# Turning and weighing the direct tiles in TensorE's early gaps of a graph layer on eight cores

## The chip, the cores and the metric

The kernel runs on all 8 cores of one Trainium2 chip. The metric is the device time of one execution in microseconds, which is that of the slowest core. Each core has TensorE (matmul, PE in the profile), VectorE (DVE), ScalarE (ACT), GpSimd (POOL), SyncE (SP) and 16 DMA engines. The cores exchange nothing: each computes 512 rows of the output from its own inputs.

## The reference

Row normalization, ReLU and one graph layer with self-loops, symmetric degree scaling, bias, a leaky ReLU and a residual:

```python
def ref(x, adj, weightr, weightd, bias):          # inside: h = relu(layernorm(x))
    A = adj + eye(4096)
    deg = A.sum(axis=1)
    dinv = where(deg > 0, rsqrt(deg), 0.0)
    A = A * dinv[:, None] * dinv[None, :]
    hw = concatenate([h[:2048] @ weightr, h[2048:] @ weightd], axis=0)
    return x + leaky_relu(A @ hw + bias, 0.01)
```

x is 4096 x 256, adj is a 4096 x 4096 matrix of zeros and ones with few ones, denser at low row numbers. All is float32.

## The kernel before

A core owns 512 nodes (4 tiles of 128, the own tiles). The other 3584 nodes are 28 tiles; tiles 0 to 13 belong to the first half (weightd), 14 to 27 to the second (weightr). The core has the adjacency columns between all nodes and its own in `adjT`, brought by seven 1 MB transfers from SP's queue. A node with no edge to an own node is not needed, so the rows of x and adj are gathered by index: VectorE finds the needed rows (`find_needed`), POOL issues one indirect DMA per tile into a ring of six slots. The gather of tile t waits until ScalarE (`act_summed`) and VectorE (`dve_taken`) have both done tile t - 6.

Per tile, ScalarE sums 2176 of the 4096 adjacency columns (L331) and VectorE the others (L484), which gives the row degrees; VectorE also normalizes the x row (`take_tile`). For each pair of tiles VectorE inverts (`invert_pair`, ends L520), ScalarE takes a root (L344), VectorE makes the scale (`scales_of_pair`, ends L540), and ScalarE scales the two rows (`scale_pair`, L352), which releases TensorE. TensorE multiplies the scaled rows with `adjT` into z (`add_tile`, L755: 4 matmuls of 512 columns per tile), one z of two banks per half. The own tiles are added to z by `add_own` (L808), tiles 0 and 1 of them to the first z and 2 and 3 to the second. VectorE takes a z out of PSUM with `take_z`, and `weigh_first` and `weigh_second` multiply it by the weights into y.

Tiles 4, 12, 20 and 24 are steered: their needed rows are gathered into other lanes to even out the load of the DMA engines (`steer`, `list_rows`), so their degrees must be turned back by TensorE with one-column matmuls (`turn_degree`, L787 to L791) before VectorE reads them (`read_degree`, L477). The pair that holds such a tile waits for this.

The last four tiles, 24 to 27 (`DIRECT`), go another way, so that little is left to do when their degrees are known: their x rows are in SBUF from the start, TensorE transposes them (`turn_direct`, L833, 4 matmuls), ScalarE copies the result out (`copy_turned`, L359), TensorE multiplies by the weights (`weigh_direct`, L843, 4 matmuls), ScalarE copies that out (`copy_weighed`, L363), and at the end VectorE scales the 256 columns (`scale_direct`, ends L593) and TensorE adds them to y (`add_direct`, L852). Turning uses the bank `deg_ps`, weighing `list_ps`.

Every engine runs its own list in order, written out by hand in loops over the tile number t. On TensorE `turn_degree(1)` comes before tile 10, `turn_degree(2)` before tile 20, own adds after tiles 4, 6, 16 and 18, turns and weighs after tiles 4, 6, 8, 10 and 12, `weigh_first` after tile 15. On ScalarE the copies come after its sums 10, 12, 14, 16 and 18. On VectorE `take_z(0)` comes after tile 16. The last tile comes in three parts of columns (L317, `sum_last`).

Of the kernel before, what the change touches and what calls it, by code (L numbers as in the profile page):

```python
# [18 lines left out]
N, C = 4096, 256  # L19
# [3 lines left out]
OWN_TILES = OWN // P  # L23
# [30 lines left out]
SCALE_OWN_AT = 6  # L54
DINV_ROW_AT = 9
SPREAD_AFTER = 3
OWN_ADDS_AFTER = (4, 6, 16, 18)
TURN_AFTER = 4
TAKE_FIRST_AT = 16
WEIGH_FIRST_AFTER = 15  # L60
SCALE_COLUMNS_AT = 17
EPS = 1e-5
# [8 lines left out]
LIST_AT = {2: 2, 7: 3}  # L71
COUNT_AT = {2: 3}
PE_STEER_AFTER = (1, 3, 6)
TURN_STEERED_BEFORE = (2, 10, 20)


def engine_of(partition):
# [3 lines left out]
def build_program():  # L81
# [15 lines left out]
    with ExitStack() as ctx:  # L97
# [145 lines left out]

        load_row, rank_row = y_ps[:, 0, 0:P], y_ps[:, 0, P:2 * P]
        load_lane, engine_row = y_ps[:, 0, 2 * P:2 * P + 1], y_ps[:, 0, 3 * P:4 * P]
        turned_block = deg_ps[:, 0:C]
        weighed_block = list_ps[:, 0:C]

        block = ctx.enter_context(nc.Block())

# [70 lines left out]
        @block.scalar  # L321
        def _(act):
            act.wait_ge(consts_ready, 1)
            nc.scalar.activation(warm[:], ones[:, 0:1], ACT.Sqrt).then_inc(act_step, 1)
            for s in (0, 1, 2):
                nc.scalar.activation(slots[:, s, :], ones[:, 0:1].broadcast_to([P, ROW]), ACT.Copy,  # L326
                                     scale=0.0).then_inc(slot_cleared[s], 1)

            def sum_columns(t, a, b, at):
                cols = columns(t, a, b)  # L330
                nc.scalar.activation(cols, cols, ACT.Copy, accum_out=sum_act[:, at:at + 1]).then_inc(act_summed, 1)  # L331

            def sum_tile(t):
                act.wait_ge(got[t % RING], arrived(t))
                sum_columns(t, 0, ACT_COLS if t < DIRECT[0] else DIRECT_ACT_COLS, t)

            def sum_last(n):
                act.wait_ge(got_last[n], 16)
                a = LAST_PARTS[n][0]
                sum_columns(LAST, a, a + LAST_ACT[n], LAST + n)  # L340

            def take_roots(count, t0, t1):
                act.wait_ge(inverse_ready, count)
                nc.scalar.activation(root[:, t0:t1], inverse[:, t0:t1], ACT.Sqrt).then_inc(rooted, 1)  # L344

            def take_pair_roots(u):
                take_roots(u + 1, 2 * u, 2 * u + 2)

            def scale_pair(u):
                act.wait_ge(c_ready, u + 1)  # L350
                for t in (2 * u, 2 * u + 1):
                    nc.scalar.activation(row_of(t), row_of(t), ACT.Copy, scale=c[:, t:t + 1]).then_inc(g_ready, 1)  # L352

            def direct_roots(n):
                take_roots(PAIRS + n + 1, DIRECT[n], DIRECT[n] + 1)

            def copy_turned(n):
                act.wait_ge(relu_turn_made, n + 1)
                nc.scalar.copy(relu_turned[:], turned_block).then_inc(relu_turned_ready, 1)  # L359

            def copy_weighed(n):
                act.wait_ge(weighed, n + 1)
                nc.scalar.copy(direct[:, n, :], weighed_block).then_inc(weighed_copied, 1)  # L363

            for t in range(DIRECT[0]):
                sum_tile(t)
                v = t // 2
                if t % 2 == 0:
                    if 0 <= v - 2 < LAGGING:
                        scale_pair(v - 2)  # L370
                else:
                    if 0 <= v - 1 <= LAGGING:
                        take_pair_roots(v - 1)
                    if v - 1 == LAGGING:
                        scale_pair(LAGGING)
                    if v > LAGGING:
                        take_pair_roots(v)
                        scale_pair(v)
                if t == DEG_ROW_AT:
                    act.wait_ge(colsum_made, 1)  # L380
                    nc.scalar.copy(deg_row[:], colsum_ps).then_inc(deg_row_ready, 1)
                if t == OWN_ROOT_AT:
                    act.wait_ge(own_inverse_ready, 1)
                    nc.scalar.activation(own_root[:], own_inv[:], ACT.Sqrt).then_inc(own_rooted, 1)
                if t == DINV_ROW_AT:
                    act.wait_ge(dinv_row_made, 1)
                    nc.scalar.copy(dinv_row[:], list_ps[:]).then_inc(dinv_row_ready, 1)
                n, odd = divmod(t - TURN_AFTER - 6, 2)
                if not odd and 0 <= n - 1 < len(DIRECT):
                    copy_weighed(n - 1)  # L390
                if not odd and 0 <= n < len(DIRECT):
                    copy_turned(n)

            sum_tile(DIRECT[0])
            direct_roots(0)
            sum_tile(DIRECT[1])
            direct_roots(1)
            sum_tile(DIRECT[2])
            sum_last(0)
            direct_roots(2)  # L400
            sum_last(1)
            sum_last(2)
            direct_roots(3)

            for b in range(OWN_TILES):
                act.wait_ge(y_made, b + 1)
                nc.scalar.copy(y_sb[:, b, :], y_block(b)).then_inc(y_copied, 1)

        @block.vector
        def _(dve):  # L410
# [165 lines left out]
            def invert_direct(t):  # L576
                one = slice(t, t + 1)
                step(nc.vector.scalar_tensor_tensor(out=product[:, one], in0=degree[:, one], scalar=FLOOR,
                                                    in1=spread[:, one], op0=ALU.max, op1=ALU.mult))
                nc.vector.reciprocal(inverse[:, one], product[:, one]).then_inc(inverse_ready, 1)  # L580
                mark(nc.vector.tensor_scalar(kept[:, 0:1], degree[:, one], FLOOR, 1.5, ALU.is_gt, ALU.mult))
                mark(nc.vector.tensor_scalar(kept[:, 1:2], degree[:, one], FLOOR, -0.5, ALU.is_gt, ALU.mult))
# [13 lines left out]
            def sum_last(n):  # L596
                dve.wait_ge(got_last[n], 16)
                a, b = LAST_PARTS[n]
                sum_columns(LAST, a + LAST_ACT[n], b, LAST + n)
# [120 lines left out]
            sum_direct(DIRECT[2])  # L720
            add_direct_sums(DIRECT[2])
            invert_direct(DIRECT[2])
            sum_last(0)
            scale_direct(2)
            add_direct_sums(LAST)
            sum_last(1)
            add_last_sums(1)
# [15 lines left out]
        def _(pe):  # L743
# [6 lines left out]
            def add_tile(t):  # L750
                pe.wait_ge(g_ready, t + 1)
                half = t // HALF
                first, last = t % HALF == 0, t in (HALF - 1, DIRECT[0] - 1)
                for k in range(KC):
                    ins = pe.matmul(z_ps[:, half, k, :], row_of(t)[:, k * P:(k + 1) * P], adjT[:, t, :],  # L755
                                    start=first, stop=last)
                    if t == DIRECT[0] - 1:
                        ins.then_inc(second_made, 1)
                if t != DIRECT[0] - 1:
                    ins.then_inc(tile_added, 1)  # L760
# [32 lines left out]
            def turn_own_degrees():  # L793
                pe.wait_ge(deg_row_ready, 1)
                for o in range(OWN_TILES):
                    ins = pe.matmul(deg_ps[:, o:o + 1], deg_row[:, o * P:(o + 1) * P], ones[0:1, 0:1],
                                    start=True, stop=True)
                ins.then_inc(deg_turned, 1)
# [5 lines left out]

            def add_own(o):
                pe.wait_ge(own_ready, o + 1)
                for k in range(KC):
                    pe.matmul(z_ps[:, o // OWN_HALF, k, :], g_own[:, o, k * P:(k + 1) * P], adjT[:, OTHERS + o, :],  # L808
                              start=False, stop=False)

            def weigh_block(half, b, k):
                return pe.matmul(y_block(b), z_sb[:, k, b * P:(b + 1) * P], w_sb[:, half, k, :], start=False,  # L812
# [46 lines left out]
            for k in range(OTHER_CHUNKS):  # L859
# [5 lines left out]
                if k in PE_STEER_AFTER:  # L865
                    steer(PE_STEER_AFTER.index(k))
            ins.then_inc(colsum_made, 1)
            turn_own_degrees()
            steer(3)

            for t in range(DIRECT[0]):
                if t in TURN_STEERED_BEFORE:
                    turn_degree(TURN_STEERED_BEFORE.index(t))
                if t == DIRECT[0] - 1:
                    turn_degree(3)
                add_tile(t)
                if t == SPREAD_AFTER:
                    spread_dinv()
                if t in OWN_ADDS_AFTER:
                    add_own(OWN_ADDS_AFTER.index(t))  # L880
                n, odd = divmod(t - TURN_AFTER, 2)
                if not odd and 0 <= n - 1 < len(DIRECT):
                    weigh_direct(n - 1)
                if not odd and 0 <= n < len(DIRECT):
                    turn_direct(n)
                if t == WEIGH_FIRST_AFTER:
                    weigh_first()
            add_direct(0)
# [67 lines left out]
```

## Time and profile before

| | us |
|---|---|
| median of 3 runs | 160.41 |
| lowest and highest | 159.57, 160.51 |
| profiled execution | 158.31 |
| span of its cores | 153.2 to 156.2 |
| slowest core read here | core 5, 156.2 |

Times are of the slowest core. The span goes from the first to the last instruction of a core. The profile names engines PE (matmul), PEld (weight load), DVE, ACT, POOL; L755 is line 755 of the kernel. A row of a timeline gives start, busy time, engine, line, operation, operands, how many, and in brackets the idle time before it with what ended it. The granted clock is 1.00 at 2.4 GHz and 0.50 at 1.2 GHz.

### The profile page before, as it was taken

How to read it: one execution, taken by the hardware profiler on the slowest of the kernel's cores; microseconds unless marked ns; L12 is line 12 of the kernel's file. 1: busy time of each engine (PE TensorE's matmuls, PEld its weight loads, DVE VectorE, ACT ScalarE, POOL GpSimd, SP SyncE). 2: the span in 40 equal slices, each digit the busy share in tenths (PEclk: the TensorE clock that was granted, in tenths of full speed). 3: DMA queues.
4: the chain of work that ended last, by engine and by line, in shares of the span. 5: the costliest groups of instructions: out<-in, count | busy, mean ns of one | idle time of the engine just before them, and what ended most of it. 6: DMA issues, size and time to landing. Idle time of an engine off the chain costs nothing.

```text
span 156.2 us, 1452 instructions; the slowest of 8 cores (153.2 to 156.2 us)
## 1 busy us (share of the span) xinstructions
PE 118.0 (76%) x344; PEld 53.9 (34%) x344; DVE 115.2 (74%) x415; ACT 87.2 (56%) x120; POOL 47.3 (30%) x51
## 2 busy tenths in 40 slices
PE   1000699999996619972999999599999949699850
PEld 1000112312112513521456556244654513458630
DVE  2459788599997999499999648448987086398863
ACT  4997000000373699664997993932968067757330
POOL 7996000374022244402276422012142700000000
PEclk9999999999999755899699999999999996999999
DMA  4999999999999999999999999999999999961003
GB/s 131 244 294 306 344 342 342 336 340 323 334 348 339 348 330 348 328 335 336 338 272 323 321 334 352 318 370 344 315 348 347 336 332 348 326 249 47 2 0 134
DMA packets 6138, 46.09 MB, mean 295 GB/s; under 512 B 2228, under 2 KB 2229, under 8 KB 3054
## 3 DMA queue, kind: packets, MB, share of 16 engines
q0 software_dynamic: 4256, 35.13, 66.6%
q1 hardware_dynamic: 1874, 10.88, 21.8%
q8 instruction: 2, 0.03, 0.1%
q14 instruction: 6, 0.05, 0.1%
HBM read 71.83 MB, written 0.52 MB: 463 GB/s over the span
## 4 chain that ended last, share of the span: by engine, by line
PE 43%; DMA 22%; DVE 16%; ACT 12%; issue 3%; SPq 1%; POOL 0%; DVEq 0%; POOLq 0%
PE z_ps L755 21%; DMA slots<-table,fetch 13%; DMA adjT<-columns 9%; PE deg_ps L746 8%; ACT slots L331 8%; PE z_ps L808 5%; DVE slots L484 3%; ACT g L352 2%; PE list_ps L843 2%; PE z_ps L812 1%; PE y_ps L812 1%; DVE own_rows L737 1%; ACT direct L352 1%; DVE own_rows L740 1%; PE deg_ps L833 1%
## 5 line engine op out<-in xcount | busy, mean ns | idle before, releaser
L331 ACT ACTIVATE slots<-slots 128x2176 f32<-128x2176 f32 (+3 forms) x30 | 56.4, 1881 | 33.4 <-DMA slots<-table,fetch 33.4
L755 PE MATMUL z_ps<-adjT,g 128*128 128x512 f32 x84 | 42.3, 644 | 4.6 <-ACT g L352 4.6
L308 POOL DMA_INDIRECT slots<-table,fetch x21 | 24.5, 1168 | 64.8 <-DVE spread L494 24.8
L746 PE MATMUL deg_ps<-adjT,ones 128*1 128x512 f32 x64 | 30.7, 639 | 12.7 <-DMA adjT<-columns 12.7
L484 DVE SCALAR_TENSOR_TENSOR slots<-slots 128x960 f32<-128x960 f32 (+3 forms) x26 | 27.9, 1072 | 0.1
L755 PEld LDWEIGHTS z_ps<-adjT,g 128*128 128x128 f32 x84 | 16.7, 208 | 23.4 <-issue 17.4
L746 PEld LDWEIGHTS deg_ps<-adjT,ones 128*1 128x1 f32 x64 | 5.4, 88 | 35.6 <-issue 22.5
L424 DVE TENSOR_REDUCE most<-adjT 128x4 f32<-128x2048 f32 x7 | 15.9, 2278 | 1.2 <-DMA adjT<-columns 1.2
L344 ACT ACTIVATE root<-inverse 128x2 f32<-128x2 f32 (+1 forms) x16 | 3.1, 197 | 17.6 <-DVE inverse L520 12.0
L755 PE MATMUL z_ps<-adjT,direct 128*128 128x512 f32 x12 | 8.1, 812 | 6.2 <-ACT direct L352 6.2
L326 ACT ACTIVATE slots<-ones 128x4352 f32<-128x4352 f32 x3 | 11.3, 3813 | 0.0
L292 POOL MEMSET slots<- 128x4352 f32 x3 | 11.0, 3717 | 0.0
L352 ACT ACTIVATE g<-g,c 128x256 f32<-128x256 f32 x21 | 9.6, 497 | 2.5 <-DVE c L540 2.5
L509 DVE BATCH_NORM_STATS2 stats<-slots 128x6 f32<-128x256 f32 x21 | 8.8, 420 | 1.0 <-DMA slots<-table,fetch 1.0
L490 DVE TENSOR_SCALAR g<-slots,meanvar 128x256 f32<-128x256 f32 x21 | 7.4, 353 | 0.7
L808 PE MATMUL z_ps<-adjT,own_rows 128*128 128x512 f32 x16 | 7.8, 613 | 0.0
L312 POOL DMA_INDIRECT slots<-adj_rows,fetch_listed x4 | 4.5, 1126 | 6.1 <-ACT slots L331 3.7
L660 DVE TENSOR_TENSOR z_sb<-z_ps,dinv_row 128x512 f32<-128x512 f32 x4 | 2.6, 683 | 4.5 <-PE z_ps L755 4.5
L852 PE MATMUL y_ps<-direct,adjT 128*128 128x256 f32 x16 | 4.3, 393 | 2.0 <-DVE direct L593 2.0
L755 PEld LDWEIGHTS z_ps<-adjT,direct 128*128 128x128 f32 x12 | 2.5, 222 | 9.4 <-ACT direct L352 7.1
L331 ACT ACTIVATION_READ_ACCUMULATOR slots<-slots 128x1 f32 x30 | 5.7, 189 | 0.0
L843 PE MATMUL list_ps<-w_sb,relu_turned 128*128 128x256 f32 x16 | 4.2, 384 | 1.9 <-ACT relu_turned L359 1.9
(134 smaller groups left out, 148.9 us busy)
## 6 DMA issues: line engine op xcount, KB each, us to landing
adjT<-columns SPq DMA_DIRECT2D x7, 1024.0 KB, 20.7
adjT<-own_columns SPq DMA_DIRECT2D x1, 1024.0 KB, 11.4
direct<-x_direct SPq DMA_DIRECT2D x1, 896.0 KB, 8.2
xs<-x_own SPq DMA_DIRECT2D x1, 512.0 KB, 4.9
w_sb<-weights SPq DMA_DIRECT2D x1, 512.0 KB
out<-own_rows SPq DMA_DIRECT2D x2, 256.0 KB, 2.1
slots<-table,fetch POOLq DMA_INDIRECT x21, 15.7
slots<-adj_rows,fetch_listed POOLq DMA_INDIRECT x4, 17.4
```

The lines of the kernel that those rows point to most:

```text
L292: nc.gpsimd.memset(slots[:, s, :], 0.0).then_inc(slot_cleared[s], 1)
L308: nc.gpsimd.indirect_dma_start(out=slots[:, t % RING, :], out_offset=None, in_=table[:, :], in_offset=at, bounds_check=len(TABLE_TILES) * ...
L326: nc.scalar.activation(slots[:, s, :], ones[:, 0:1].broadcast_to([P, ROW]), ACT.Copy, scale=0.0).then_inc(slot_cleared[s], 1)
L331: nc.scalar.activation(cols, cols, ACT.Copy, accum_out=sum_act[:, at:at + 1]).then_inc(act_summed, 1)
L352: nc.scalar.activation(row_of(t), row_of(t), ACT.Copy, scale=c[:, t:t + 1]).then_inc(g_ready, 1)
L424: step(nc.vector.tensor_reduce(most[:, s], adjT[:, s, :], AX_X, ALU.max, apply_absolute_value=True))
L484: return mark(nc.vector.scalar_tensor_tensor(out=left, in0=left, scalar=0.0, in1=right, op0=ALU.add, op1=ALU.add, accum_out=sum_dve[:, at: ...
L490: return nc.vector.tensor_scalar(g[:, t % BUFS, :], x_rows(t), meanvar[:, t, 0:1], 0.0, ALU.subtract, ALU.max)
L509: read = mark(nc.vector.bn_stats(stats[:, t, :], x_rows(t)))
L746: ins = pe.matmul(colsum_ps, ones[:, 0:1], adjT[:, t, :], start=(first and t == t0), stop=(last and t == t1 - 1))
L755: ins = pe.matmul(z_ps[:, half, k, :], row_of(t)[:, k * P:(k + 1) * P], adjT[:, t, :], start=first, stop=last)
L808: pe.matmul(z_ps[:, o // OWN_HALF, k, :], g_own[:, o, k * P:(k + 1) * P], adjT[:, OTHERS + o, :], start=False, stop=False)
```

## The change

The direct tiles are turned and weighed in the two banks of the second z (`z_ps[:, 1, 0]` and `z_ps[:, 1, 1]`) in place of `deg_ps` and `list_ps`. On TensorE the first turn comes right after the column sums, weighs 0 and 1 and turns 1 and 2 before tile 0, weigh 2 and turn 3 after tile 1, weigh 3 after tile 3. On ScalarE the copies follow its sums 2 to 6. `turn_degree` moves to before tiles 0, 8, 19 and 23, the own adds to after tiles 3, 3, 7 and 9, the taking of the first z to VectorE's tile 17. Own tile 2 is now the first to write the second z and waits until all weighed tiles are copied out. In the tail the scaling of direct tile 2 (tile 26) comes before the first part of the last tile, on ScalarE and on VectorE.

```diff
@@ -54,9 +54,9 @@
 SCALE_OWN_AT = 6
 DINV_ROW_AT = 9
 SPREAD_AFTER = 3
-OWN_ADDS_AFTER = (4, 6, 16, 18)
-TURN_AFTER = 4
-TAKE_FIRST_AT = 16
+OWN_ADDS_AFTER = (3, 3, 7, 9)
+COPY_TURNED_FROM = 2
+TAKE_FIRST_AT = 17
 WEIGH_FIRST_AFTER = 15
 SCALE_COLUMNS_AT = 17
 EPS = 1e-5
@@ -71,7 +71,7 @@
 LIST_AT = {2: 2, 7: 3}
 COUNT_AT = {2: 3}
 PE_STEER_AFTER = (1, 3, 6)
-TURN_STEERED_BEFORE = (2, 10, 20)
+TURN_STEERED_BEFORE = (0, 8, 19, 23)
 
 
 def engine_of(partition):
@@ -243,8 +243,8 @@
 
         load_row, rank_row = y_ps[:, 0, 0:P], y_ps[:, 0, P:2 * P]
         load_lane, engine_row = y_ps[:, 0, 2 * P:2 * P + 1], y_ps[:, 0, 3 * P:4 * P]
-        turned_block = deg_ps[:, 0:C]
-        weighed_block = list_ps[:, 0:C]
+        turned_block = z_ps[:, 1, 0, 0:C]
+        weighed_block = z_ps[:, 1, 1, 0:C]
 
         block = ctx.enter_context(nc.Block())
 
@@ -385,10 +385,10 @@
                 if t == DINV_ROW_AT:
                     act.wait_ge(dinv_row_made, 1)
                     nc.scalar.copy(dinv_row[:], list_ps[:]).then_inc(dinv_row_ready, 1)
-                n, odd = divmod(t - TURN_AFTER - 6, 2)
-                if not odd and 0 <= n - 1 < len(DIRECT):
+                n = t - COPY_TURNED_FROM
+                if 0 <= n - 1 < len(DIRECT):
                     copy_weighed(n - 1)
-                if not odd and 0 <= n < len(DIRECT):
+                if 0 <= n < len(DIRECT):
                     copy_turned(n)
 
             sum_tile(DIRECT[0])
@@ -396,8 +396,8 @@
             sum_tile(DIRECT[1])
             direct_roots(1)
             sum_tile(DIRECT[2])
+            direct_roots(2)
             sum_last(0)
-            direct_roots(2)
             sum_last(1)
             sum_last(2)
             direct_roots(3)
@@ -720,8 +720,8 @@
             sum_direct(DIRECT[2])
             add_direct_sums(DIRECT[2])
             invert_direct(DIRECT[2])
+            scale_direct(2)
             sum_last(0)
-            scale_direct(2)
             add_direct_sums(LAST)
             sum_last(1)
             add_last_sums(1)
@@ -750,7 +750,7 @@
             def add_tile(t):
                 pe.wait_ge(g_ready, t + 1)
                 half = t // HALF
-                first, last = t % HALF == 0, t in (HALF - 1, DIRECT[0] - 1)
+                first, last = t == 0, t in (HALF - 1, DIRECT[0] - 1)
                 for k in range(KC):
                     ins = pe.matmul(z_ps[:, half, k, :], row_of(t)[:, k * P:(k + 1) * P], adjT[:, t, :],
                                     start=first, stop=last)
@@ -804,9 +804,11 @@
 
             def add_own(o):
                 pe.wait_ge(own_ready, o + 1)
+                if o == OWN_HALF:
+                    pe.wait_ge(weighed_copied, len(DIRECT))
                 for k in range(KC):
                     pe.matmul(z_ps[:, o // OWN_HALF, k, :], g_own[:, o, k * P:(k + 1) * P], adjT[:, OTHERS + o, :],
-                              start=False, stop=False)
+                              start=(o == OWN_HALF), stop=False)
 
             def weigh_block(half, b, k):
                 return pe.matmul(y_block(b), z_sb[:, k, b * P:(b + 1) * P], w_sb[:, half, k, :], start=False,
@@ -865,24 +867,26 @@
                 if k in PE_STEER_AFTER:
                     steer(PE_STEER_AFTER.index(k))
             ins.then_inc(colsum_made, 1)
+            turn_direct(0)
             turn_own_degrees()
             steer(3)
+            for n in range(2):
+                weigh_direct(n)
+                turn_direct(n + 1)
 
             for t in range(DIRECT[0]):
                 if t in TURN_STEERED_BEFORE:
                     turn_degree(TURN_STEERED_BEFORE.index(t))
-                if t == DIRECT[0] - 1:
-                    turn_degree(3)
                 add_tile(t)
+                if t == 1:
+                    weigh_direct(2)
+                    turn_direct(3)
                 if t == SPREAD_AFTER:
+                    weigh_direct(3)
                     spread_dinv()
-                if t in OWN_ADDS_AFTER:
-                    add_own(OWN_ADDS_AFTER.index(t))
-                n, odd = divmod(t - TURN_AFTER, 2)
-                if not odd and 0 <= n - 1 < len(DIRECT):
-                    weigh_direct(n - 1)
-                if not odd and 0 <= n < len(DIRECT):
-                    turn_direct(n)
+                for o in range(OWN_TILES):
+                    if t == OWN_ADDS_AFTER[o]:
+                        add_own(o)
                 if t == WEIGH_FIRST_AFTER:
                     weigh_first()
             add_direct(0)
```

## Rows read from the trace of the kernel before

**Rows 1.** Cores: span and mean granted clock, the slowest one read here.

```profile
core 5: 156.2 us, clock 0.933
```

**Rows 2.** Page: clock and DMA tenths, 40 slices of 3.9 us; gather queue.

```profile
PEclk9999999999999755899699999999999996999999
DMA  4999999999999999999999999999999999961003
...
q0 software_dynamic: 4256, 35.13, 66.6%
```

**Rows 3.** Windows: busy us, PEclk, DMA share, GB/s; cores 5, 7, 0.

```profile
28.00:68.00 40.00, 32.78 (x97) 12.73 (x97) 32.49 (x125) 20.97 (x27) 14.46 (x13) 0.83 1.00 335
68.00:80.00 12.00, 8.14 (x18) 3.43 (x17) 11.36 (x48) 7.30 (x13) 3.85 (x3) 0.86 0.84 278
80.00:136.00 56.00, 50.36 (x148) 25.68 (x146) 36.80 (x135) 37.74 (x59) 15.77 (x14) 0.97 1.00 335
...
68.00:80.00 12.00, 8.13 (x19) 3.58 (x18) 11.29 (x49) 7.96 (x12) 4.07 (x4) 0.86 0.80 256
...
68.00:80.00 12.00, 8.14 (x19) 3.66 (x18) 11.29 (x49) 8.64 (x14) 4.09 (x4) 0.86 0.99 339
```

**Rows 4.** Timeline of POOL, core 5: gathers of tiles 12, 13, 14 and 26.

```profile
63.61 0.99 POOL L312 DMA_INDIRECT slots<-adj_rows,fetch_listed  x1 [0.54 <-issue]
71.60 0.99 POOL L308 DMA_INDIRECT slots<-table,fetch  x1 [7.00 <-DVE spread L494]
75.31 0.99 POOL L308 DMA_INDIRECT slots<-table,fetch  x1 [2.72 <-issue]
...
119.36 0.99 POOL L312 DMA_INDIRECT slots<-adj_rows,fetch  x1 [3.55 <-ACT slots L331]
```

**Rows 5.** Timeline of DVE, core 5: degrees of tiles 4 and 20 read.

```profile
64.97 0.22 DVE L477 TENSOR_SCALAR degree<-y_ps,inv_number 128x1 f32<-128x1 f32 x1 [2.00 <-PE y_ps L791]
...
124.92 0.22 DVE L477 TENSOR_SCALAR degree<-deg_ps,inv_number 128x1 f32<-128x1 f32 x1 [4.24 <-PE deg_ps L791]
```

**Rows 6.** Timeline of PE, core 5: steer, tiles, a weigh and a turn.

```profile
54.62 0.27 PE L778 MATMUL y_ps<-before,need 128*128 128x128 bf16 x1
57.79 6.50 PE L755 MATMUL z_ps<-adjT,g 128*128 128x512 f32 x8 [2.90 <-ACT g L352]
...
73.11 3.24 PE L755 MATMUL z_ps<-adjT,direct 128*128 128x512 f32 x4 [3.86 <-ACT direct L352]
...
83.95 1.03 PE L843 MATMUL list_ps<-w_sb,relu_turned 128*128 128x256 f32 x4
84.81 0.61 PE L833 MATMUL deg_ps<-ident,direct 128*128 128x128 f32 x4
85.25 3.60 PE L755 MATMUL z_ps<-adjT,g 128*128 128x512 f32 x8
...
127.15 2.67 PE L755 MATMUL z_ps<-adjT,direct 128*128 128x512 f32 x4 [2.34 <-ACT direct L352]
```

**Rows 7.** Line L312 at 119.3 to 119.5 us: tile 26's gather, issue to landing.

```profile
DMA to landing us min/median/max: 19.8/19.8/19.8
```

**Rows 8.** Timeline of ACT, core 5: sums 4, 6, 7, 26, scales, a copy.

```profile
55.25 2.00 ACT L331 ACTIVATE slots<-slots 128x2176 f32<-128x2176 f32 x1
57.25 0.89 ACT L352 ACTIVATE g<-g,c 128x256 f32<-128x256 f32 x2
...
60.24 2.00 ACT L331 ACTIVATE slots<-slots 128x2176 f32<-128x2176 f32 x1
...
63.03 2.00 ACT L331 ACTIVATE slots<-slots 128x2176 f32<-128x2176 f32 x1
...
72.55 0.51 ACT L352 ACTIVATE direct<-direct,c 128x256 f32<-128x256 f32 x1 [4.54 <-DVE c L540]
...
90.88 0.37 ACT L359 COPY relu_turned<-deg_ps 128x256 f32<-128x256 f32 x1
...
141.54 2.00 ACT L331 ACTIVATE slots<-slots 128x2176 f32<-128x2176 f32 x1
```

## The prediction

> **What bounds the kernel now.** The table of cores comes first: core 5 is among the slowest, 156.2 us [rows 1]. All working below is on core 5, whose profiled execution took 158.31 us, so 2.1 us lie around the span. That execution is 2.1 us under the median of the runs shown, 160.41; differences are added to both.
>
> Then the page's slices. The DMA engines are full from the second slice on and fall off after 140 us [rows 2]. By stage, core 5 moves 335 GB/s at a DMA share of 1.00 from 28 to 68 us and again from 80 to 136; between them, from 68 to 80, only 278 GB/s at 0.84 [rows 3]. That dip is 16% of 12 us, 1.9 us of transfer time lost. Core 7 has the same dip (0.80), core 0 none (0.99) [rows 3]. So from the first gather to 140 us the gathered rows are the bound, and an engine matters only where it makes a gather start too late, or in the tail.
>
> Why the dip: a gather is issued when ScalarE and VectorE have both summed the tile six earlier. POOL sent tile 12's at 63.61 and then sat 7.00 us until VectorE had taken tile 7 [rows 4]. VectorE was late there because it had waited 2.00 us for TensorE's turned degree of tile 4 [rows 5], which stands behind tiles 0 and 1 at a low clock (8 matmuls 6.50 us; 8 of the same took 3.60 later) [rows 6].
>
> The tail: tile 26's gather left at 119.36 and took 19.8 us, so it landed at 139.2; ScalarE began its sum at 141.54 [rows 4, 7, 8]. ScalarE and VectorE are 2.3 us behind the data there, because TensorE, busy for 50.4 of the 56 us from 80 to 136 [rows 3], hands the turned degree of tile 20 over late: VectorE waits 4.24 us for it [rows 5]. Those 2.3 us are all that faster compute can win in the tail.
>
> **The change part by part.** (1) The degree of tile 4 is turned before tile 0. It needs ScalarE's sum of tile 4. VectorE's 2.00 us wait goes; alone it would be worth up to the dip's 1.9 us.
>
> (2) The four direct tiles (turn: 4 matmuls and a copy; weigh: 4 matmuls and a copy) leave the full stretch, where from start to start of the rows they take TensorE 0.44 + 0.86 each, 5.2 us in all [rows 6]. Own adds 0 and 1, of the shape of a tile's matmuls (8 in 3.4 us), move into the gap behind tile 3, 3.86 us long [rows 6]. So the degrees of tiles 12 and 20 come earlier and the tail's 2.3 us can be won. The first z at 17 lets VectorE take tile 17 before it waits for TensorE.
>
> (3) The copies move on ScalarE from its tiles 10 to 18 to its tiles 2 to 6, and have no cover there. ScalarE runs in order: behind a copy that waits stands the next tile's sum, behind that the slot, behind that POOL's next gather. Followed on core 5, a sum being 2.0 us and a copy 0.3 [rows 8]:
>
> After sum 3 the copies need weigh 0 and turn 1, which come after the last steer matmul (54.62 + 0.27 = 54.9) [rows 6]. No turn or weigh in the trace runs at half clock. Bounds: the rows at full clock, 1.3 us, and twice that, 2.6. I take 2.6, since the slices from 54.7 to 62.5 us read 5 tenths [rows 2]. So turn 1 ends at 57.5 and sum 4 starts at 57.9 in place of 55.25.
>
> After sum 4, two scales (0.8) and two copies (0.5): sum 5 starts at 61.2 and ends at 63.2. TensorE has weighed 1 and turned 2 from 58.0 to 60.7.
>
> After sum 5 the copies need weigh 2 and turn 3, which stand behind degree 4, tile 0 and tile 1. From 60.7: 0.6 for the degree (64.29 to 64.97 before, with the handover [rows 5, 6]), 3.4, 1.3, so 66.0; copies and handovers 0.6. Sum 6 starts at 66.6 in place of 60.24, 6.4 later.
>
> After sum 6 (68.6) ScalarE scales tiles 2 and 3 and then waits for weigh 3, which stands behind both: first scale 69.0, + 3.4 + 0.9 = 73.3, copy 73.7. Sum 7 starts at 73.7 in place of 63.03 and ends at 75.7.
>
> Before, ScalarE sat idle for 4.54 us up to 72.55 [rows 8], so part of this is slack that it had; the rest is loss. Tile 13's gather leaves 0.9 us after sum 7 (as before after VectorE's), at 76.6 against 71.60: 5.0 later. VectorE needs ScalarE's root of pair 4, 5 before it takes tile 8: root 75.9, scales 0.5, tile 8 taken 2.0 later, so tile 14's gather leaves at 79.3 against 75.31 [rows 4]: 4.0 later. Tile 12's leaves 0.9 after sum 6, at 69.5 against 63.61, when the engines have run nearly dry. The gathers behind follow tile 14's. Since the dip shows that nothing is queued at that place on core 5, what tile 14's is late stays to the end: 4.0 us. Bounds: 0 with a queue as on core 0, 5.0 if tile 13's lateness counts in full.
>
> (4) TensorE is then idle from 66.0 to 69.0. Does its clock fall? Behind 2.34 us idle at 127.15, the 4 matmuls of a tile took 2.67 us, where 8 take 3.60 [rows 6], so it fell there. If it falls before tiles 2 and 3, they and weigh 3 take up to 1.6 us more, as far as the low spell of some 3 us goes (one slice of 6 tenths near 76 us and one near 131 [rows 2]). Bounds 0 and 1.6; I take 0.8, since the fall may come too late.
>
> A sentence of its own for a page: the Trainium skill (TensorE: Matmul & The Clock Gate, The HAM clock gate) has it that the engine is throttled by default and that activity releases it. By that rule the work put into the early gap raises the clock sooner; weigh 0 and turn 1 would take 1.3 and not 2.6, with no fall before tile 2, and the sum would be 2.1 lower.
>
> (5) The tail: scale_direct(2) moves ahead of the last tile's first part on both engines. ScalarE's root no longer hides behind VectorE's sum: 0.2 us, too small for the bounds above. Own adds 2 and 3, degree 20 one tile sooner and `start` on another matmul cost nothing: the gathers bring 35.13 MB for 28 tiles [rows 2], at 335 GB/s a tile every 3.7 us, and TensorE needs 1.7 for one. If that cover were gone, the own adds would cost their 3.4.
>
> **Sum:** 4.0 + 0.8 of late gathers, less 2.3 won in the tail: 2.5 us. 158.31 + 2.5 = 160.8 for an execution like the profiled one, 160.41 + 2.5 = 162.9 for the median.
>
> **The rivals.** *Faster: the queue covers ScalarE's waits.* Core 0 shows no dip [rows 3]: it has rows in flight through POOL's pause. If the slowest cores lose under 0.7 us of transfer time, the tail decides: 160.41 - 2.3 = 158.1. It decides from a delay of the last landing under 0.7 us. Against it: cores 5 and 7 starve already with tile 13's gather at 71.6. The skill (Perfetto Trace Analysis, Optimization Strategies) says to keep the matmul engine going and to clear what leaves it idle; by that rule this rival is the likeliest, and the trace bears it out only as far as VectorE waits for TensorE at tiles 4 and 20.
>
> *Within 1%: the clock is up.* Weigh 0 and turn 1 at full clock, no fall before tile 2: 4.0 - 1.3 = 2.7 late, net 0.4, 160.8. For it: TensorE has work from before 54.6 us on with short breaks. Against: the slices at 5. A wait that only moves from VectorE to ScalarE, with nothing gained or lost, gives 160.4 and belongs here.
>
> *Slower still: the tail is not won.* The first z is taken a tile later behind rows that are late, weigh_first follows it, and degree 20 is late again: nothing comes off the 4.8, 165.2.
>
> **How the numbers follow.** Measurements of this kernel tell about 1% (1.6 us) from no change. My forecast, late gathers with a net of 1.6 to 4: 0.45. Clock up, or terms that cancel: 0.28. Queue covers: 0.19. Tail not won: 0.08. So slower 0.53, same 0.28, faster 0.19. The range runs from just above the faster case, 158.4, to the last, 165.4; my case alone spans 162.0 to 164.5.
>
> **What the profile would show.** Right: ScalarE idle at the copies L359 and L363, 2 us after sum 3, 2 to 3 after sum 5, 4 after sum 6; tile 13's gather at 75 to 78 us; a DMA share under 0.7 from 68 to 80; ScalarE's sum of tile 26 within 0.5 us of its landing; no wait of VectorE at L477 for tile 4. Wrong: tile 13's gather before 73, a dip no deeper than before, or the last gathers landing under 1 us later. Then the forecast falls.

## The result, and the profile after

| | before | after |
|---|---|---|
| median, four runs each on one chip | 160.12 | 168.12 |
| lowest and highest | 159.57, 160.51 | 167.08, 168.31 |
| profiled execution | 158.31 | 168.18 |
| spans of the cores | 153.2 to 156.2 | 156.5 to 166.2 |
| span of core 5 | 156.2 | 165.1 |

The changed kernel takes 1.049 of the time before (95% interval 1.043 to 1.055): 8.0 us slower. Predicted were 2.5 us slower, 162.9, in a range up to 165.4. The sign is right, the size three times too small, and the time lies outside the range. Ratios, here and below, compare only executions in which no half of the chip ran longer than the other at a lower clock, so a ratio can differ from the quotient of two medians.

In the changed kernel's profile the turn stands at L835, the weigh at L845, the own add at L810, weigh_first at L814 and L821, `add_direct` at L854.

From the page of the changed kernel (its slowest core, 0, 166.2 us; 40 slices of 4.2 us, rows as in [rows 2]; then the gather queue, and the group of the copies out of a weigh with the idle time before them):

```profile
PEclk9999999999996599659999999995555999759999
DMA  4999999999999999882389999999999999930003
...
q0 software_dynamic: 4256, 34.66, 62.3%
...
L363 ACT COPY direct<-z_ps 128x256 f32<-128x256 f32 x4 | 1.5, 367 | 10.6 <-PE z_ps L845 10.6
```

The DMA row now goes down to 2 and 3 in the two slices from 75 to 83 us. ScalarE waits 10.6 us at its four copies. And the clock row has a stretch that before did not have: four slices at 5 from 112 to 129 us.

The page in [rows 2] is core 3's, which spans 156.2 us like core 5. Core 5's own rows before show the dip (8 and 7 tenths from 70 to 78 us) and a low clock from 51 us on:

```profile
PEclk9999999999998555899699999999999996999999
DMA  5999999999999999998799999999999999960003
```

To compare like with like, core 5 again. Its windows after, columns as in [rows 3]:

```profile
28.00:68.00 40.00, 33.93 (x120) 15.67 (x118) 31.47 (x121) 18.70 (x29) 13.30 (x12) 0.91 0.98 335
68.00:80.00 12.00, 11.29 (x24) 5.17 (x25) 7.85 (x35) 6.05 (x10) 1.98 (x2) 0.86 0.59 176
80.00:100.00 20.00, 18.29 (x47) 8.03 (x46) 17.32 (x69) 17.96 (x28) 10.10 (x8) 1.00 0.92 286
100.00:120.00 20.00, 15.40 (x34) 7.56 (x32) 15.11 (x48) 12.98 (x17) 4.97 (x4) 0.74 1.00 345
```

The DMA share from 68 to 80 us is 0.59 (0.84 before), and from 80 to 100 it is 0.92: 0.41 of 12 us, 0.08 of 20 us and 0.02 of 40 us of transfer time are lost, 7.3 us, where before it was 1.9.

ScalarE on core 5, its copies and sums (start, busy, and in brackets the idle time before and its releaser):

```profile
56.44 0.37 ACT L363 COPY direct<-z_ps 128x256 f32<-128x256 f32 x1 [2.36 <-PE z_ps L845]
...
57.56 2.02 ACT L331 ACTIVATE slots<-slots 128x2176 f32<-128x2176 f32 x1
...
60.89 2.03 ACT L331 ACTIVATE slots<-slots 128x2176 f32<-128x2176 f32 x1
...
64.77 0.37 ACT L363 COPY direct<-z_ps 128x256 f32<-128x256 f32 x1 [1.58 <-PE z_ps L845]
...
65.49 2.02 ACT L331 ACTIVATE slots<-slots 128x2176 f32<-128x2176 f32 x1
...
74.34 0.37 ACT L363 COPY direct<-z_ps 128x256 f32<-128x256 f32 x1 [5.95 <-PE z_ps L845]
74.61 2.02 ACT L331 ACTIVATE slots<-slots 128x2176 f32<-128x2176 f32 x1
...
131.88 0.20 ACT L344 ACTIVATE root<-inverse 128x2 f32<-128x2 f32 x1 [7.03 <-DVE inverse L520]
...
148.87 2.00 ACT L331 ACTIVATE slots<-slots 128x2176 f32<-128x2176 f32 x1
```

The sums of tiles 4 to 7 start at 57.56, 60.89, 65.49 and 74.61; the last row is the sum of tile 26. POOL on core 5, the gathers of tiles 12, 13, 14 and 26 [rows 4]:

```profile
68.54 0.99 POOL L312 DMA_INDIRECT slots<-adj_rows,fetch_listed  x1 [2.60 <-ACT slots L331]
77.60 0.99 POOL L308 DMA_INDIRECT slots<-table,fetch  x1 [8.07 <-ACT slots L331]
80.19 0.99 POOL L308 DMA_INDIRECT slots<-table,fetch  x1 [1.60 <-DVE spread L494]
...
121.46 0.99 POOL L312 DMA_INDIRECT slots<-adj_rows,fetch  x1 [3.60 <-ACT slots L331]
```

Tile 13's gather leaves at 77.60 after ScalarE's sum of tile 7 (71.60 before, after VectorE). TensorE on core 5, weigh 0 and turn 1, tiles 2 and 3, weigh 3, the first rows of `weigh_first`, and the last additions of the kernel:

```profile
54.38 2.02 PE L845 MATMUL z_ps<-w_sb,relu_turned 128*128 128x256 f32 x4
56.19 1.06 PE L835 MATMUL z_ps<-ident,direct 128*128 128x128 f32 x4
...
68.04 5.40 PE L755 MATMUL z_ps<-adjT,g 128*128 128x512 f32 x8 [2.86 <-ACT g L352]
73.28 1.03 PE L845 MATMUL z_ps<-w_sb,relu_turned 128*128 128x256 f32 x4
...
111.08 1.19 PE L821 MATMUL y_ps<-bias_sb,ones 1*128 1x256 f32 x2 [4.60 <-DVE z_sb L660]
112.19 2.07 PE L814 MATMUL y_ps<-w_sb,z_sb 128*128 128x256 f32 x4
...
157.44 2.04 PE L854 MATMUL y_ps<-direct,adjT 128*128 128x256 f32 x4 [2.27 <-DVE direct L593]
```

And VectorE on core 5, the degree of tile 4, the taking of the first z, and the degree of tile 20 [rows 5]:

```profile
65.87 0.22 DVE L477 TENSOR_SCALAR degree<-y_ps,inv_number 128x1 f32<-128x1 f32 x1
...
109.65 1.29 DVE L660 TENSOR_TENSOR z_sb<-z_ps,dinv_row 128x512 f32<-128x512 f32 x2
...
131.04 0.22 DVE L477 TENSOR_SCALAR degree<-deg_ps,inv_number 128x1 f32<-128x1 f32 x1 [6.00 <-PE deg_ps L791]
```

The wait for tile 4's degree is gone. The wait for tile 20's has grown from 4.24 to 6.00 us. The first z is taken at 109.65, and TensorE, idle for 4.60 us until then, runs all of `weigh_first` at half clock, from 111.08 until tile 16's matmuls start at 123.52, 12.4 us; 4 matmuls take 2.07 us, where they took 1.13 before. The row of before, and tile 16's in the changed kernel:

```profile
107.76 1.13 PE L812 MATMUL y_ps<-w_sb,z_sb 128*128 128x256 f32 x4
...
123.52 6.84 PE L755 MATMUL z_ps<-adjT,g 128*128 128x512 f32 x12
```

Core 5's 8.9 us (165.1 - 156.2) divide by rows. Tile 26's rows land at 144.4 (121.46 and 22.9 us of transfer), 5.2 after before's 139.2. ScalarE starts on them 4.5 us behind the landing, against 2.3: 2.2 more. From there to the end of the span are 16.2 us (165.1 - 148.87), against 14.7: 1.5 more, with the last `add_direct` at half clock. Of these 1.5, 0.4 go with the new order of the tail: on the cores 0, 1, 3 and 5, this stretch is 14.6 to 14.9 us in the kernel before and in every kernel below that keeps the old order, and 15.1 or more in every kernel that has the new one.

Core 0, now the slowest, went from 155.6 to 166.2 us. Its tile 26 lands at 144.0 instead of 135.4, 8.6 later; the lag behind the landing grows from 5.3 to 7.0 us, and the end by 0.2.

### The profile page after: what moved, and what is told of

Read it like the earlier page. It is cut to its first block, busy times and chain, and to the rows that moved or that the text cites. A ratio compares the mean times of both kernels' runs of the same rounds, so it can differ in the third digit from the quotient of the medians.

```text
span 166.2 us, 1453 instructions; the slowest of 8 cores (156.5 to 166.2 us)
## 1 busy us (share of the span) xinstructions
PE 127.6 (77%) x344; PEld 59.8 (36%) x344; DVE 116.7 (70%) x415; ACT 87.7 (53%) x120; POOL 46.6 (28%) x51
## 4 chain that ended last, share of the span: by engine, by line
DMA 35%; PE 29%; ACT 13%; DVE 12%; issue 7%; SPq 3%; POOL 0%; POOLq 0%; DVEq 0%
DMA slots<-table,fetch 21%; PE z_ps L755 14%; DMA adjT<-columns 14%; ACT slots L331 10%; PE z_ps L814 2%; PE y_ps L814 2%; PE z_ps L845 2%; SPq L257 2%; DVE slots L484 2%; PE y_ps L821 1%; PE z_ps L821 1%; PE deg_ps L796 1%; DVE own_rows L737 1%; DVE g L490 1%; DVE own_rows L740 1%
## 5 line engine op out<-in xcount | busy, mean ns | idle before, releaser
L755 PE MATMUL z_ps<-adjT,g 128*128 128x512 f32 x84 | 46.4, 700 | 7.4 <-ACT g L352 7.4
L746 PE MATMUL deg_ps<-adjT,ones 128*1 128x512 f32 x64 | 29.9, 625 | 12.1 <-DMA adjT<-columns 12.1
L755 PEld LDWEIGHTS z_ps<-adjT,g 128*128 128x128 f32 x84 | 18.1, 223 | 29.2 <-issue 19.8
L537 DVE TENSOR_TENSOR square<-root 128x2 f32<-128x2 f32 x12 | 1.9, 158 | 10.9 <-ACT root L344 10.9
L755 PE MATMUL z_ps<-adjT,direct 128*128 128x512 f32 x12 | 6.0, 618 | 2.3 <-ACT direct L352 2.3
L810 PE MATMUL z_ps<-adjT,own_rows 128*128 128x512 f32 x16 | 7.4, 592 | 0.0
L363 ACT COPY direct<-z_ps 128x256 f32<-128x256 f32 x4 | 1.5, 367 | 10.6 <-PE z_ps L845 10.6
L312 POOL DMA_INDIRECT slots<-adj_rows,fetch_listed x4 | 4.0, 990 | 8.8 <-DVE spread L494 5.9
L814 PE MATMUL z_ps<-w_sb,z_sb 128*128 128x256 f32 x16 | 6.2, 527 | 0.0
L814 PE MATMUL y_ps<-w_sb,z_sb 128*128 128x256 f32 x16 | 6.2, 527 | 0.0
```

The costliest lines, as they stand in the source:

```text
L746: ins = pe.matmul(colsum_ps, ones[:, 0:1], adjT[:, t, :], start=(first and t == t0), stop=(last and t == t1 - 1))
```

## The experiments

Two theories stood after this. **Gathers alone:** ScalarE's copies delay gathers 13 and 14, and all the loss follows from the transfer time lost there. **Gathers and clock:** late rows also leave TensorE idle, its clock falls, and the low clock is a second loss on top. Each kernel's ratio is to the kernel before on the same chip. Gains and losses of whole kernels are told as differences of these ratios, times 160.1 us; their intervals reach some 1 to 2 us to either side, and the changed kernel itself was not run again beside them. Spans of single cores are of one execution each, unless a range is given.

**One copy out of the way.** The changed kernel; the last copy out of a weigh moves from behind ScalarE's sum 6 to behind sum 8.

```diff
-                if 0 <= n - 1 < len(DIRECT):
+                if 0 <= n - 1 < len(DIRECT) - 1:
                     copy_weighed(n - 1)
+                if t == 8:
+                    copy_weighed(3)
```

> The changed kernel with one ScalarE instruction moved: the copy of the last weighed direct tile comes after sum 8 in place of sum 6. Theory A (ScalarE's wait for TensorE, 7.25 us at that copy, makes the gathers late): the wait goes, sum 7 starts near 69 in place of 76.5, tile 13's gather leaves near 73 in place of 79.5, and the time falls to 161 to 164 from 168.1. Theory B (the loss is made later, by the first z taken a tile later and weighed at a low clock): 167 to 168. Theory C (the early waits after sums 3 to 5 are enough): 165 to 167.

162.45 us, ratio 1.016 (1.005 to 1.026): 0.033 or 5.3 us less than the changed kernel. This copy no longer waits, and the gathers 13 and 14 of core 5 leave 4.1 and 3.0 us sooner:

```profile
73.49 0.99 POOL L308 DMA_INDIRECT slots<-table,fetch  x1 [3.13 <-ACT slots L331]
77.20 0.99 POOL L308 DMA_INDIRECT slots<-table,fetch  x1 [2.72 <-issue]
```

The DMA share from 68 to 80 us is 0.78 on core 5 in place of 0.59. So most of the loss hangs on one copy that waits. `weigh_first` still runs at half clock here (clock 0.67 from 100 to 120 us), behind 2.85 us idle, so the rest of the loss need not all be in the gathers. Its first rows on core 5:

```profile
106.97 1.19 PE L823 MATMUL y_ps<-bias_sb,ones 1*128 1x256 f32 x2 [2.85 <-DVE z_sb L662]
108.09 2.08 PE L816 MATMUL y_ps<-w_sb,z_sb 128*128 128x256 f32 x4
```

**All direct work back late.** The changed kernel with the turns, weighs and copies in their old places and banks; own adds, turned degrees, first z at 17 and tail order stay changed.

```diff
-COPY_TURNED_FROM = 2
+TURN_AFTER = 4
-        turned_block = z_ps[:, 1, 0, 0:C]
-        weighed_block = z_ps[:, 1, 1, 0:C]
+        turned_block = deg_ps[:, 0:C]
+        weighed_block = list_ps[:, 0:C]
...
-                if t == 1:
-                    weigh_direct(2)
-                    turn_direct(3)
...
+                n, odd = divmod(t - TURN_AFTER, 2)
+                if not odd and 0 <= n - 1 < len(DIRECT):
+                    weigh_direct(n - 1)
+                if not odd and 0 <= n < len(DIRECT):
+                    turn_direct(n)
```

> The changed kernel with the direct tiles turned, weighed and copied in their old places and banks; own adds after tiles 3, 3, 7, 9, degrees before 0, 8, 19, 23, first z at 17 and the new order of the tail stay. Theory A: no ScalarE wait is left early, so the time is at or under the kernel before, 157 to 160. Theory B: the first z and the own adds are still as in the changed kernel, so 165 to 168.

157.47 us in four runs, with the kernel before at 159.65. The same kernel, seven runs more:

> The second trial once more, in more rounds beside these: it gave 157.5. Expected 157 to 158.5, a ratio of 0.98 to 0.99 to the kernel before, clear of no change. If its first measurement was luck of the chip, 159 to 160.

157.23 us, ratio 0.986 (0.980 to 0.993): it beats both kernels. Core 5 of its first profile, windows, and POOL with the gathers of tiles 13 and 14:

```profile
68.00:80.00 12.00, 10.77 (x33) 5.29 (x32) 11.21 (x50) 10.27 (x15) 4.84 (x4) 1.00 0.98 330
```

```profile
68.78 0.99 POOL L308 DMA_INDIRECT slots<-table,fetch  x1 [5.03 <-DVE spread L494]
72.49 0.99 POOL L308 DMA_INDIRECT slots<-table,fetch  x1 [2.72 <-issue]
```

Moving the direct tiles early costs the whole loss and more: 1.049 against 0.986, or 10 us. With that undone, the rest of the change gains 0.014 or 2.2 us, near the 1.9 at most that the prediction had priced for the early degree: gather 13 leaves 2.8 us sooner than before, the dip is gone (0.98), and core 5's span is 152.2 us against 156.2.

**The clock before tile 2.** The changed kernel with four extra matmuls, whose results are not used, behind turn 3.

```diff
                     turn_direct(3)
+                    for _ in range(4):
+                        pe.matmul(list_ps[:], ones[:], adjT[:, 0, :], start=True, stop=True)
```

> The changed kernel with four matmuls of 512 columns into an idle bank (3.4 us at full clock, results unused) in TensorE's gap before tile 2. If the fall of the clock in that gap is what stretched tiles 2 and 3 from 3.4 to 6.7 us, they run at full clock, ScalarE's wait at the last copy falls from 7.25 to about 4 us and the time by 2 to 4 us, to 164 to 166. If the clock plays no part, tiles 2 and 3 start 0.6 us later and the time stays at 168 or a little over.

167.41 us, ratio 1.050 (1.040 to 1.061), as the changed kernel, and not the 164 to 166 expected. On core 5 tiles 2 and 3 run at full clock (8 matmuls in 3.60 us, 5.40 in the changed kernel), the copy waits 4.55 us in place of 5.95 and gather 13 leaves at 76.50, 1.1 sooner. Core 0's span goes from 166.2 to 161.5, but core 5's stays at 164.8: there TensorE is then idle for 5.20 us ahead of `weigh_first`, which runs at half clock again.

**The first z at 16.** The changed kernel with one constant back.

```diff
-TAKE_FIRST_AT = 17
+TAKE_FIRST_AT = 16
```

> The changed kernel with the first z taken at VectorE's tile 16 again. Theory B: TensorE has the first z two to three us sooner, does not idle before it, weighs it at full clock and hands the degree of tile 20 over in time: 162 to 165. Theory A: the gathers are as late as before, the time changes by at most 2 us: 166 to 168.

164.06 us, ratio 1.030 (1.022 to 1.038): 3.0 us less, and 3.8 on core 5 (161.3). Gather 13 of core 5 is as late as ever (78.88), but the first z is taken at 104.84, TensorE is not idle ahead of `weigh_first`, and `weigh_first` runs at full clock:

```profile
107.94 0.69 PE L821 MATMUL y_ps<-bias_sb,ones 1*128 1x256 f32 x2
108.56 1.13 PE L814 MATMUL y_ps<-w_sb,z_sb 128*128 128x256 f32 x4
```

Tile 20's degree is read at 125.89, without a wait.

**Both mended.** The edits of "one copy out of the way" and "the first z at 16" together.

> The changed kernel with both edits of the first two trials: the last weighed tile's copy after sum 8, the first z at tile 16. Theory now: two separate losses, late gathers (A, about 4 to 5 us) and the low clock at the first z (B, about 4 us). If they are separate, both edits together give 158.5 to 161, near the kernel before. If both edits took away the same loss, it stays at 161.5 to 164.

159.75 us, ratio 0.996 (0.989 to 1.003): no difference from before. 8.4 us are recovered, where 5.3 and 3.0 add up to 8.3: the two losses stand beside each other. It is still 0.010 or 1.6 us above the kernel with all direct work late; its gathers 12 and 13 leave at 69.16 and 73.29 us on core 5, there at 62.75 and 68.78.

**Only the clock of the first z.** The changed kernel with five extra matmuls, results not used, between tile 15 and `weigh_first`. The order and the place of z stay.

```diff
                 if t == WEIGH_FIRST_AFTER:
+                    pe.wait_ge(dinv_row_ready, 1)
+                    for _ in range(5):
+                        pe.matmul(list_ps[:], ones[:], adjT[:, 0, :], start=True, stop=True)
                     weigh_first()
```

> The changed kernel with five matmuls of 512 columns into an idle bank (4.3 us at full clock, results unused) between tile 15 and the weighing of the first z; the first z is still taken at tile 17. If the loss B is the clock, which falls while TensorE waits for the first z, weighing takes 6.8 us in place of 12.4 and the time falls by 3 to 5 us, to 163 to 165. If B is only that the first z is taken later, whatever the clock, the time stays within 1 us of 168.

166.53 us, ratio 1.041 (1.032 to 1.051): 1.2 us less than the changed kernel, within the intervals, and between the two expectations, so the whole kernel's time decides nothing here. TensorE on core 5, the extra matmuls (L893), the first rows of `weigh_first`:

```profile
106.45 4.45 PE L893 MATMUL list_ps<-adjT,ones 128*128 128x512 f32 x10
111.16 0.67 PE L821 MATMUL y_ps<-bias_sb,ones 1*128 1x256 f32 x2 [0.26 <-DVE z_sb L660]
111.76 1.13 PE L814 MATMUL y_ps<-w_sb,z_sb 128*128 128x256 f32 x4
```

On this core it is the cleanest test: the first z is taken at 109.73, as in the changed kernel (109.65), so little but the clock differs. `weigh_first` goes at full clock, tile 20's degree is read at 124.30 without a wait (131.04 with 6.00 us), and the span is 161.2 us, 3.9 less. Over four executions core 5 spans 158.2 to 164.0 us here, 159.1 to 161.3 with "the first z at 16" and 165.1 to 166.6 in the changed kernel, so most of what that edit won on this core is the clock's. The whole kernel wins less since core 3 ends last now, at 163.8: there ScalarE waits 2.96 us for rows up to 133.98 and TensorE is idle for 5.92 us ahead of tile 22, which goes at half clock. Why its rows come later than core 5's wasn't pursued.

**Both clocks.** Three extra matmuls before tile 2 and five before `weigh_first`, nothing else of the changed kernel touched.

> The changed kernel with fillers both in the gap before tile 2 (three matmuls of 512 columns) and before the weighing of the first z (five). All early and middle matmuls should run at full clock with the schedule of the changed kernel. Theory (late rows 5 us, low clock 3 to 4 us): 163.5 to 165.5. If the clock costs nothing by itself: 167 to 168.

163.35 us, ratio 1.024 (1.015 to 1.033): 4.0 us less than the changed kernel, from matmuls that compute nothing. Alone the ones before tile 2 (four there) gave nothing and the ones before `weigh_first` 1.2; since the slowest core decides, neither need show its worth before the other is there. What is left, 0.024 or 3.9 us, stands beside gathers that are still late (core 5's gather 13 at 76.25). This bears out "Gathers and clock"; the time is just under the 163.5 to 165.5 expected.

**Late gathers alone.** The kernel before; POOL holds tile 13's gather until tile 4, the fifth, has been added to z.

```diff
                     pool.wait_ge(act_summed, t - RING + 1)
+                if t == 13:
+                    pool.wait_ge(tile_added, 5)
```

> The kernel before with one wait added on POOL: the gather of tile 13 is held until tile 4 is added to z, near 77 us in place of 71, as late as in the changed kernel. Nothing else is changed. Theory A: late gathers alone cost their lateness less what the tail had in hand, 2 to 4 us, so 162 to 164. Rival: the queue of the DMA engines covers it, 160 to 161.

164.65 us, ratio 1.028 (1.017 to 1.040), 4.5 us more than before and a little over the 162 to 164 expected. Core 5, gathers of tiles 12, 13 and 14 (the lines stand two lower in this kernel):

```profile
63.63 0.99 POOL L314 DMA_INDIRECT slots<-adj_rows,fetch_listed  x1 [0.53 <-issue]
76.51 0.99 POOL L310 DMA_INDIRECT slots<-table,fetch  x1 [11.89 <-DVE spread L496]
77.77 0.99 POOL L310 DMA_INDIRECT slots<-table,fetch  x1 [0.27 <-issue]
```

Gather 13 leaves 4.9 us late and the kernel loses 4.5, with `weigh_first` at full clock (4 matmuls in 1.13 us): about what "both clocks" leaves over, 3.9. So the loss of 8.0 is about half gathers and half clock, and the theory "gathers alone" falls. The halves are rough. This kernel isn't free of the low clock (on core 5 the 12 matmuls ahead of `weigh_first` took 6.70 us, 5.31 before), and of core 5's 5.4 us only 2.7 are a later landing of tile 26 (141.9); the other 2.7 are ScalarE's lag behind it, 5.1 us in place of 2.4.

**The place of z alone.** The kernel before with the first z at 17.

> The kernel before with the first z taken at VectorE's tile 17, nothing else. If taking it later is bad only when the rows arrive late (B needs A), the time stays within 1.5 us of the kernel before. If the later place is bad in itself, 162 to 164.

160.47 us, ratio 0.995 (0.988 to 1.002). The place is harmless where the rows are on time, and costs 3.0 us where they are late ("the first z at 16").

**What wins in the good version.** "All direct work back late" with the first z at 16; and, with the first z left at 17, "All direct work back late" with the own adds back after tiles 4, 6, 16 and 18:

> The second trial (direct tiles in their old places, the rest of the change) with the first z at tile 16. Where no row is late and TensorE keeps its clock, the place of the first z should not matter much: 157 to 159, beside 157.5 with tile 17. If tile 17 is the source of the second trial's gain, 159.5 to 160.5.

> The second trial with the own adds back after tiles 4, 6, 16 and 18 too; left of the change are the earlier turned degrees, the first z at 17 and the order of the tail. Theory: the gain comes from the turned degrees, for which VectorE waited 2.0 and 4.2 us before; then 157 to 158.5. Rival: it comes from the own adds, which fill the gap behind tile 3 and leave the full stretch; then 159.5 to 160.5.

157.32 us, ratio 0.986 (0.977 to 0.995), and 157.83 us, ratio 0.982 (0.975 to 0.988). Neither edit takes the gain away, so it needs neither the place of z nor the own adds. The second kernel differs from the one before in the turned degrees, the first z at 17, which alone gave nothing that can be measured, and the order of the tail, which wasn't run by itself. Tile 20's degree is not it: in the second kernel's profile core 5 still waits 4.89 us for tile 20's degree, longer than before (4.24), but reads tile 4's at 62.80 and tile 12's at 87.23 without a wait, sends gather 13 at 69.44 and has a DMA share of 1.00 from 68 to 80 us. The gain is there by 69.44, where gather 13 leaves 2.2 us sooner than before, so tile 4's early degree is the likeliest source; it was not run by itself.

## Why the prediction came out as it did

**What bounds the kernel: right in the main.** The dip was the place where it could be made worse: holding one gather 4.9 us cost 4.5. The rows read as core 5's from the page were core 3's [rows 2]; for the clock this changes little, since core 5 shows the same 5 tenths from 54.7 to 62.5 us. Core 3 has no dip (DMA share 0.97 from 68 to 80 us) and is as slow. It fetches 35.13 MB, core 5 34.52; at 335 GB/s the 0.61 MB are 1.8 us by estimate, about what core 5 loses in its dip. But core 0's tile 26 landed at 135.4, 5.3 us before ScalarE's sum: there the engines bound the tail, and not the rows.

**The degree of tile 4 removes VectorE's wait: right.** 65.87 without a wait. In the changed kernel the gain is swallowed, since the gather now waits for ScalarE; with the direct work late it comes out.

**ScalarE blocked at its copies: right in place and nearly in size on core 5.** Predicted and measured: sum 4 at 57.9 and 57.56, sum 5 at 61.2 and 60.89, sum 6 at 66.6 and 65.49, sum 7 at 73.7 and 74.61; gathers 12, 13 and 14 at 69.5, 76.6, 79.3 and 68.54, 77.60, 80.19. The wait after sum 5, called 2 to 3 us, was 1.58. That after sum 6, called 4, was 5.95. Weigh 0 and turn 1 ran at half clock, as taken from the slices (2.02 and 1.06 us); the sentence by the Trainium skill's page "TensorE: Matmul & The Clock Gate", The HAM clock gate, which would have had them at 1.3 us together, was not borne out there, but right behind them tiles 0 and 1 ran at full clock (8 matmuls in 3.68 us, 6.50 before).

**"I take 0.8" for the clock before tile 2: under-sized.** Behind 2.86 us idle the 8 matmuls took 5.40 us on core 5, 1.8 more than at full clock, and 6.70 on core 0, 3.1 more. Both are over the bound of 1.6, which had one low spell of 3 us for its measure. Core 0, whose full queue the faster rival leaned on, was hit hardest (gather 13 at 79.48, 7.25 us idle at the last copy) and became the slowest core.

**"Less 2.3 won in the tail": this step failed, with its sign.** It held that work taken off TensorE in the full stretch would let degree 20 come in time, so that ScalarE would start on tile 26 at its landing. It started 4.5 us behind. In that term's place stand + 2.2 of lag and + 1.5 at the end, + 3.7 on core 5; the term was 6.0 off. (Of the 1.5, 0.4 are the new tail order, costed at 0.2, and the rest goes with the low clock.) The chain: rows late by 5 us, VectorE takes z only behind tile 17's late rows, TensorE has nothing to do for 4.6 us, its clock falls, `weigh_first` lasts 12.4 us instead of the 6.7 from 107.14 to 113.79 before, degree 20 stands behind it. Two kernels show it: the first z at 16, and extra matmuls ahead of a z at 17, each take the wait for degree 20 away. So "the first z at 17 lets VectorE take tile 17 before it waits", costed at nothing, was wrong as well, though only with late rows. The working counted busy time that left a stretch and never asked whether TensorE would still be busy enough to keep its clock once rows were late, though it had just asked that for tile 2. The rival "the tail is not won" had the mechanism up to degree 20 but priced it as nothing gained; it lacked the clock.

The term was not empty, it hung on the clock. With "both clocks" core 5 lands tile 26 at 143.4, 4.2 later than before, starts its sum at once (143.47) and spans 158.6 us: what the prediction had for this core, 156.2 + 2.5 = 158.7. Core 3 of the same execution still lags 3.8 us and spans 161.4, so it isn't won on every core.

In the good version the term comes and goes. Degree 20 is read after 0.86 us of waiting in the first profile, yet ScalarE starts tile 26 2.3 us behind its landing as before (137.04, landing 134.7), while VectorE waits 4.41 us for tile 24's degree; in the second profile, with the same 4.41 us, it starts 0.7 behind (136.78, landing 136.0). What both have is an earlier landing, by 4.5 and 3.2 us, with gather 26 leaving 5.6 and 5.5 us sooner (113.78 and 113.84).

**The sum.** On core 5, 5.2 of landing (predicted 4.8) and 3.7 of tail (predicted -2.3) make 8.9. By the experiments on the whole kernel: 4.5 for late gathers by themselves and 4.0 for the clock, against 8.0 measured; predicted were 4.8 for both together, less 2.3. Of the rivals, "the queue covers" fails on core 0 itself, whose landing came 8.6 us later.

**What stays open.** The own adds by themselves are below what these runs tell apart. So is the tail order in the whole kernel's time; the 0.4 us come from rows of single cores. Not traced are the 1.6 us between "both mended" and the good version, and why cores with the same program differ by 3 us and more in the lag behind tile 26.

## What to carry to other kernels

A copy that frees a bank is cheap only where the engine that makes it isn't the one that frees gather slots: price a new wait on an in-order engine by the next gather that it makes late, for here a late gather came back almost whole (4.9 us held, 4.5 lost). Where rows come later, ask of TensorE's next long idle time whether the clock survives it; work behind an idle time of 2 to 5 us has to be priced at half clock as well as at full. And when a term says "won", look at what stands next in that queue before booking it.

## What the chip showed that was not expected

- Matmuls whose results nobody uses made the kernel faster, from 1.049 of before's time to 1.024, by keeping TensorE's clock up. By the Trainium skill's rule that activity releases the clock (TensorE: Matmul & The Clock Gate, The HAM clock gate), this is what they should do; the runs agree, with 2.07 and 1.13 us for the same 4 matmuls.
- How long the fall lasts can't be told from the idle time. Behind 4.60 us idle in the changed kernel, and behind 2.85 us in "one copy out of the way", all 12.4 us of `weigh_first` ran at 1.2 GHz, though TensorE was busy throughout; behind 2.86 us idle ahead of tile 2 it was one group of 8 matmuls, in part (5.40 us in place of 3.60).
- Taking the low clock before tile 2 away shortened core 0 by 4.7 us (166.2 to 161.5; over four executions 163.6 to 166.2 and 161.4 to 162.8) and left the kernel's time where it was, as core 5 held it with the other low stretch. On eight cores a cause can be shown on one core and still be invisible in the median.
